# A recurrence that feeds a router: another order of TensorE's and VectorE's work within a turn

## The chip, the cores and the metric

One core of a Trainium2 chip runs the kernel. Its engines run side by side and meet at semaphores: TensorE (PE; PEld are its weight loads), VectorE (DVE), ScalarE (ACT), GpSimd (POOL) and SyncE (SP), which issues DMAs. The metric is device microseconds of a whole execution, lower is better.

## The reference, cut to what matters

The input `x` and `adj` are 128 x 128 x 128 (batch, position, feature). Two residual layers:

```python
# layer 1, on a layernorm of x
beta = einsum('bld,du->blu', seq, e_weight) / max(sum(graph, 2), EPS)
agg  = einsum('blu,blm->bmu', beta, graph)
h_t  = tanh(agg_t @ Wx + h_{t-1} @ Wh + b)        # scan over 128 positions
x    = x + ys
# layer 2, on a layernorm of x: 16 experts, each token goes to the best 2
topk_vals, topk_idx = top_k(x @ gate_w + gate_b, 2);  topk_w = softmax(topk_vals)
h    = relu(x @ w1[e] + b1[e]);  expert_out = h @ w2[e] + b2[e]
moe  = sum over the two experts of topk_w * expert_out
x    = x + layernorm(x_in + moe) * gamma + beta
```

## The kernel before, in words

The program has two blocks of instructions, and the engines leave the first one together. The first block has an aggregation stage (to about 76 us) and the **recurrent stage** (to about 271 us). The second block has two **passes** over the tokens, each expert's tokens together: the first for each token's first expert, the second for its second.

The recurrent stage works in 32 **quads** of 4 positions, that is 4 tiles of 128 tokens. Its body is written out (no loop) on all engines, each with its own order of instructions; the order below is written by hand, and nothing but it and the semaphores decides what runs when.

TensorE's `steps(q)` has four steps k = 0 to 3 for quad q, a **turn**. Each step has one matmul by `Wh` (L454) that needs the tanh of the step before, and ScalarE makes the next tanh of it (L548). Between the steps TensorE does what other quads need: `fresh(q + 1)` (L445, the input's share of the next quad), `turn_h(q - 1)` (L406, four transposes of the hidden state), `logits(q - 2)` (L424), `count(q - 4)` (L436 to L439: how many earlier tokens chose each expert) and `turn_x(q - 1)` (L414).

VectorE's turn t (`odd(t)` or `even(t)`) does for quad t - 1: `tile_a` (L616: the residual sum, needs `turn_h`, the load of `x2r` and a free slot of `st`), `tile_b` (L623, statistics) and `tile_b2` (L630). For quad t - 3 the gates: `gate_1` and `gate_2` (L690, L697: logits times rstd, plus bias), `gate_3` (L708, the eight largest), `apart` (L717), `gate_4` (L724, their indices), `gate_5` (L733: `hot`, one-hot rows that `count` reads). `gate_1` to `apart` come for two quads at once, in odd turns. For quad t - 4 the places: `place_1` (L753), `place_2` (L764), `place_3` (L769), which add up the counts and pick each token's row number. In even turns also the layernorm's inverse root, ten small operations that each need the one before (L642 to L677), and `soft_2`, `soft_3` (L741, L745) for the softmax's weights.

GpSimd then sends the quad: `send(q)` is four indirect DMAs (L224) into `rows_by_first`, each putting 128 rows of `st` at their places. `st` has 8 slots: `tokens(q)` on ScalarE (L540) and `tile_a(q)` wait until quad q - 8 has been sent.

ScalarE does, between the tanhs: `x1T_out` (L523), `tokens`, `exps` and `sums` (L529, L533: softmax), and it centres `W2` (`w2_mean`, `w2_centre`).

SyncE issues the loads of `x2r` (L258, `tiles(q)`): the one for quad q, 4 slots deep, waits for `tile_a(q - 4)`. Behind the load for quad 7 stand in SyncE's queue a filling of `rows_by_second`, `w1`, `b1` (two slow loads, L280), `gamma` and `beta`, and then the load for quad 8.

At the end of the stage VectorE makes the tables for the passes out of the last counts (L861 to L897), and SyncE starts the first pass when the tables are there and all scatters have landed. Ahead of the stage VectorE prepares the second biases (L786 to L797): `b2`, centred and split into three bf16 parts in `b2s`, which TensorE uses in the passes (L1041).

Of the kernel before, what the change touches and what calls it, by code (L numbers as in the profile page):

```python
# [9 lines left out]
ALU = mybir.AluOpType  # L10
# [26 lines left out]
def build(nc, x, adj, eW, Wx, Wh, b, gate_w, gate_b, w1, b1, w2, b2, gamma, beta, out):  # L37
# [11 lines left out]
    with ExitStack() as ctx:  # L49
# [115 lines left out]
        s_root = sem("s_root")  # L165
        s_keep = sem("s_keep")
# [215 lines left out]
        def _(pe):  # L382
# [65 lines left out]
            def steps(q, u):  # L448

                for k in range(QUAD):  # L450
# [23 lines left out]
            turn_h(NQ - 1, UN - 1)  # L474
            logits(NQ - 2, UN - 2)
            count(NQ - 4, UN - 4)
            turn_x(NQ - 1, SLOTS - 1)
            logits(NQ - 1, UN - 1)
            for n in range(3, 0, -1):
                count(NQ - n, UN - n)  # L480
# [9 lines left out]
        def _(act):  # L490
# [52 lines left out]
            def steps(q, u):  # L543
                for k in range(QUAD):
# [5 lines left out]
                    if k == 0 and beyond(q, 2):  # L550
# [30 lines left out]
            x1T_out(NQ - 2, UN - 2)  # L581
            x1T_out(NQ - 1, UN - 1)
            for p in range(NPAIR - 2, NPAIR):
                exps(p)
                sums(p)
# [5 lines left out]
        def _(dve):  # L591
# [191 lines left out]
            dve.wait_ge(r_b2, 16 * 4)  # L783

            B = 3 * NE
            link(v.memset(b2s[:, :], 0.0))  # L786
            link(v.tensor_reduce(b2m[0:B, :], b2k[0:B, :], AX_X, ALU.add))
            link(v.tensor_scalar(b2m[0:B, :], b2m[0:B, :], -1.0 / P, None, ALU.mult))
            link(v.tensor_scalar(b2k[0:B, :], b2k[0:B, :], b2m[0:B, :], None, ALU.add))
            link(v.tensor_copy(b2hi[0:B, :], b2k[0:B, :]))  # L790
            link(v.tensor_tensor(b2k[0:B, :], b2k[0:B, :], b2hi[0:B, :], ALU.subtract))
            link(v.tensor_copy(b2mid[0:B, :], b2k[0:B, :]))
            link(v.tensor_tensor(b2k[0:B, :], b2k[0:B, :], b2mid[0:B, :], ALU.subtract))
            link(v.tensor_copy(b2lo[0:B, :], b2k[0:B, :]))
            link(v.tensor_copy(b2s[0:B, :], b2lo[0:B, :]))
            link(v.tensor_copy(b2s[0:2 * NE, :], b2mid[0:2 * NE, :]))
            link(v.tensor_copy(b2s[0:NE, :], b2hi[0:NE, :]))  # L797
# [14 lines left out]
            def odd(t):  # L812
# [3 lines left out]
                one(tile_b, t - 1)  # L816
                pair(gate_1, p)
                one(tile_b2, t - 1)
                pair(gate_2, p)
                one(place_1, t - 4)  # L820
                pair(gate_3, p)
                one(place_2, t - 4)
                pair(apart, p)
                one(gate_4, t - 3)
                one(place_3, t - 4)
                one(gate_5, t - 3)

            def even(t):

                p = (t - 2) // 2  # L830
                one(tile_a, t - 1)
                one(tile_b, t - 1)
# [4 lines left out]
                one(place_1, t - 4)  # L837
                pair(root_0, p)
                pair(soft_2, p - 1)
                pair(sq_0, p)  # L840
                one(place_2, t - 4)
                pair(ag_0, p)
                pair(soft_3, p - 1)
                pair(in_0, p)
                one(place_3, t - 4)
# [51 lines left out]
            v.tensor_scalar(sti[:, :, :], si[:, :, :], float(P), None, ALU.mult).then_inc(tables, 1)  # L897

# [30 lines left out]
        with nc.Block() as block:  # L929
# [72 lines left out]
            def _(pe):  # L1002
# [4 lines left out]
                pe.wait_ge(tables, 1)  # L1007

# [246 lines left out]
```

## Time and profile before

| | us |
|---|---|
| median of the 3 runs (lowest to highest) | 694.06 (693.23 to 696.75) |
| the profiled execution | 693.63 |
| its span, first to last instruction | 691.8 |

| engine | busy us in the span | share |
|---|---|---|
| PE | 526.6 | 76% |
| DVE | 511.9 | 74% |
| ACT | 401.5 | 58% |
| POOL | 467.5 | 68% |

Mean durations (ns) of VectorE's operations in the stage: L616 `tile_a` 686, L753 `place_1` 314, L764 `place_2` 279, L769 `place_3` 270, L690 `gate_1` 272, L697 `gate_2` 257, L741 `soft_2` 192, L745 `soft_3` 165.

How to read it: the shares are means over stages with different limits. In the page's list of costliest groups GpSimd's `L224 POOL DMA_INDIRECT rows_by_first<-st` stands with 128 instructions of 984 ns and 59.3 us idle ahead of them, 36.3 of that released by nothing the profile shows (0.3 us at each). The page's part on DMA issues gives 2.8 us from issue to landing as the median of the `x2r` loads. A timeline row gives the start in the span and the duration; an idle time ahead of an instruction and what ended it stand in brackets. A "turn" of VectorE is told from one L616 to the next.

### The profile page before, as it was taken

What the parts mean: (1) busy time and instruction counts of PE and PEld (TensorE: products, weight loads), DVE (VectorE), ACT (ScalarE), POOL (GpSimd) and SP (SyncE); (2) the same over time, 40 slices, a digit from 0 to 9 for tenths busy, and PEclk for the clock granted to TensorE, in tenths of its full rate; (3) what the DMA queues carried; (4) which work ended last, traced back from release to release, by engine and by line L of the source; (5) the groups of instructions that cost most, each with busy time, mean ns of one, the idle gap of its engine ahead of it and who ended that gap; (6) DMA issues with size and microseconds to landing.
All of it is one profiled execution on the core that took longest, in us unless ns stands there. A gap on an engine that the chain in (4) does not pass through costs nothing.

```text
span 691.8 us, 17131 instructions
## 1 busy us (share of the span) xinstructions
PE 526.6 (76%) x4140; PEld 478.3 (69%) x4140; DVE 511.9 (74%) x2551; ACT 401.5 (58%) x1313; POOL 467.5 (68%) x526
## 2 busy tenths in 40 slices
PE   1766899799988610999999999400999999999920
PEld 1655677677767510999999999400899999999920
DVE  5998588799999740688888888300599999999950
ACT  2889656466655300566666666200888888888810
POOL 3666717677777773377777777773177777777775
PEclk9988899899999655899999999755999999999975
DMA  8999649533332131689876564433997667664110
GB/s 215 288 283 281 179 151 273 159 115 111 105 116 88 54 121 55 165 277 314 246 223 205 191 201 150 149 124 101 308 299 217 203 204 212 202 186 140 49 49 7
DMA packets 115093, 121.38 MB, mean 175 GB/s; under 512 B 19017, under 2 KB 99613, under 8 KB 115008
## 3 DMA queue, kind: packets, MB, share of 16 engines
q1 hardware_dynamic: 95936, 76.79, 39.8%
q0 software_dynamic: 17920, 43.03, 17.3%
q8 instruction: 36, 0.59, 0.4%
q10 hardware_dynamic: 1152, 0.56, 0.3%
q14 instruction: 49, 0.40, 0.2%
HBM read 68.67 MB, written 55.90 MB: 180 GB/s over the span
## 4 chain that ended last, share of the span: by engine, by line
PE 38%; ACT 7%; POOL 7%; issue 4%; DVE 2%; DMA 1%; SPq 1%; POOLq 0%; ACTq 0%; DVEq 0%
PE bank L1028 19%; PE bank L1044 15%; POOL rows_by_second L224 5%; ACT hs L1096 5%; PE bank L1017 3%; ACT xT L1077 3%; POOL out_dram L224 2%; PE bank L1041 2%; DMA R<-rows_by_second 1%; DVE R L1197 0%; DVE R L1165 0%; DMA rows_by_second<-R 0%; DMA R<-rows_by_first 0%; DVE R L1189 0%; DVE fst L1175 0%
## 5 line engine op out<-in xcount | busy, mean ns | idle before, releaser
L224 POOL DMA_INDIRECT out_dram<-R x144 | 143.5, 996 | 67.1 <-issue 38.4
L224 POOL DMA_INDIRECT rows_by_second<-R x144 | 146.1, 1014 | 61.4 <-issue 36.6
L1096 ACT ACTIVATE hs<-bank,wr 128x128 f32<-128x128 f32 x432 | 127.6, 368 | 86.0 <-PE bank L1028 82.4
L1044 PE MATMUL bank<-W,hs 128*128 x1152 | 175.8, 288 | 0.0
L224 POOL DMA_INDIRECT rows_by_first<-st x128 | 126.0, 984 | 59.3 <-issue 36.3
L1028 PE MATMUL bank<-xT,wr 128*128 128x128 f32 x1152 | 158.8, 282 | 7.6 <-ACT xT L1077 7.4
L1044 PEld LDWEIGHTS bank<-W,hs 128*128 128x128 f32 x1152 | 151.3, 191 | 3.5
L1028 PEld LDWEIGHTS bank<-xT,wr 128*128 128x128 f32 x1152 | 142.9, 195 | 15.1 <-ACT xT L1077 14.7
L1165 DVE SCALAR_TENSOR_TENSOR R<-bank,R 128x128 f32<-128x128 f32 x288 | 87.3, 344 | 66.1 <-PE bank L1044 62.9
L1085 ACT COPY wr<-W1b 128x258 f32 x288 | 105.1, 427 | 29.8 <-PEq L899 29.7
L1017 PE MATMUL bank<-ident,R 128*128 128x128 f32 x288 | 44.3, 277 | 68.2 <-DMA R<-rows_by_second 41.5
L1017 PEld LDWEIGHTS bank<-ident,R 128*128 128x128 f32 x288 | 34.5, 144 | 68.9 <-DMA R<-rows_by_second 41.7
L548 ACT ACTIVATE HT<-bank,bcol 128x128 f32<-128x128 f32 x128 | 47.0, 367 | 56.9 <-PE bank L454 53.4
L1077 ACT COPY xT<-bank 128x512 f32<-128x512 f32 x72 | 42.9, 596 | 47.8 <-PE bank L1017 47.8
L454 PE MATMUL bank<-HT,Wh_sb 128*128 128x128 f32 x254 | 58.9, 314 | 15.3 <-ACT HT L548 14.6
L454 PEld LDWEIGHTS bank<-HT,Wh_sb 128*128 128x128 f32 x254 | 41.0, 192 | 42.7 <-ACT HT L548 42.1
L1041 PE MATMUL bank<-b2s,sel 128*128 128x128 bf16 x288 | 63.1, 219 | 0.3 <-ACT hs L1096 0.3
L398 PE MATMUL bank<-aq,xs 128*128 128x128 f32 x256 | 43.1, 325 | 24.0 <-ACT xs L505 24.0
L1143 DVE TENSOR_SCALAR R<-R 128x128 f32<-128x128 f32 x144 | 42.1, 363 | 25.2 <-DMA R<-rows_by_first 25.2
L398 PEld LDWEIGHTS bank<-aq,xs 128*128 128x128 f32 x256 | 37.5, 228 | 29.5 <-ACT xs L505 18.0
L1154 DVE TENSOR_SCALAR hs<-bank,wr 128x128 f32<-128x128 f32 x144 | 43.6, 344 | 10.5 <-PE bank L1028 10.5
L505 ACT ACTIVATE xs<-xq,scq 128x128 f32<-128x128 f32 x128 | 40.8, 393 | 9.7 <-POOL scq L327 8.8
(137 smaller groups left out, 804.3 us busy)
## 6 DMA issues: line engine op xcount, KB each, us to landing
R<-rows_by_second SPq DMA_DIRECT2D x144, 196.0 KB
R<-rows_by_first SPq DMA_DIRECT2D x144, 68.0 KB
xq<-in_x_dram SPq DMA_DIRECT2D x32, 256.0 KB, 4.2
aq<-in_adj_dram SPq DMA_DIRECT2D x32, 256.0 KB, 4.9
x2r<-in_x_dram SPq DMA_DIRECT2D x32, 256.0 KB, 2.8
rows_by_second<-filler SPq DMA_DIRECT2D x1, 3136.0 KB, 12.0
rows_by_second<-filler SPq DMA_DIRECT2D x16, 196.0 KB
rows_by_second<-R POOLq DMA_INDIRECT x144
```

The source lines that it names most:

```text
L224: return nc.gpsimd.indirect_dma_start(dst, bass.IndirectOffsetOnAxis(ap=idx, axis=0), src, None, bounds_check=limit[n], oob_is_err=False)
L398: i = mm(ps_agg[u % 2][:, j * P:(j + 1) * P], xs[:, u % 2, j * P:(j + 1) * P], aq[:, u, j * P:(j + 1) * P], start=True, stop=True)
L454: mm(ps_rnn[u % 2][:, k * P:(k + 1) * P], Wh_sb[:, :], HT[:, h, ((k - 1) % QUAD) * P:((k - 1) % QUAD + 1) * P], start=False, stop=True, sk ...
L548: a(HT[:, u % 2, k * P:(k + 1) * P], ps_rnn[u % 2][:, k * P:(k + 1) * P], ACT.Tanh, bias=bcol[:, :]).then_inc(s_th, 1)
L1017: i = nc.tensor.transpose(ps_z[:, j * P:(j + 1) * P], R[:, u, j, C_Z:C_Y], ident[:, :])
L1028: i = mm(ps_h[c][h][:, (j % 2) * P:(j % 2 + 1) * P], wr[:, u % 2, j, c * P:(c + 1) * P], xT[:, u % 2, j * P:(j + 1) * P], start=True, stop ...
L1041: mm(o, sel[:, bass.ds(e[k], 1), :].rearrange("p o m -> p (o m)"), b2s[:, :], start=True, stop=False, skip_group_check=True)
L1044: i = mm(o, hs[:, h, c, k * P:(k + 1) * P], W2[:, bass.ds(e[k], 1), c, :].rearrange("p o f -> p (o f)"), start=False, stop=c == 1, skip_gr ...
L1077: nc.scalar.copy(xT[:, u % 2, :], ps_z[:, :]).then_inc(e_xe, 1)
L1085: i = nc.scalar.copy(wr[:, u % 2, j, :], W1b[:, bass.ds(e, 1), :].rearrange("p o f -> p (o f)"))
L1096: i = a(hs[:, h, c, k * P:(k + 1) * P], ps_h[c][h][:, k * P:(k + 1) * P], ACT.Relu, bias=wr[:, u % 2, 2 * h + k, F + c:F + c + 1])
L1165: i = v.scalar_tensor_tensor(out=y, in0=ps_o[h][:, k * P:(k + 1) * P], scalar=R[:, u, j, w:w + 1], in1=y if r else R[:, u, j, C_Z:C_Y], op ...
```

## The change

Three things are done.

1. TensorE: `turn_h` and `count` are in step 0, `logits` alone in step 1, `fresh` in step 2, `turn_x` in step 3 as before. `count` of the quads 28 and 29 moves within the end.
2. VectorE: the places (and in even turns `soft_2`, `soft_3`) stand right behind `tile_a`. In odd turns the gates follow them, `tile_b` and `tile_b2` come last. In even turns the root's ten operations come last, with nothing between them. ScalarE's `exps` and `sums` go from step 1 to step 0, `tokens` from step 0 to step 1.
3. VectorE prepares the second biases behind the tables, and TensorE waits for a new semaphore `s_b2s` ahead of the passes.

```diff
@@ TensorE, steps
-                    if k == 0 and not (isinstance(q, int) and q == NQ - 1):
+                    if k == 0 and q > 0:
+                        turn_h(q - 1, u - 1)
+                    if k == 0 and q > 3:
+                        count(q - 4, u - 4)
+                    if k == 1 and q > 1:
+                        logits(q - 2, u - 2)
+                    if k == 2 and q < NQ - 1:
                         fresh(q + 1, u + 1)
-                    if k == 1 and beyond(q, 1):
-                        turn_h(q - 1, u - 1)
-                    if k == 1 and beyond(q, 2):
-                        logits(q - 2, u - 2)
-                    if k == 2 and beyond(q, 4):
-                        count(q - 4, u - 4)
-                    if k == 3 and beyond(q, 1):
+                    if k == 3 and q > 0:
                         turn_x(q - 1, u - 1)
@@ ScalarE, steps
-                    if k == 1 and q % 2 == 0 and q > 3:
+                    if k == 0 and q % 2 == 0 and q > 3:
                         exps(q // 2 - 2)
                         sums(q // 2 - 2)
-                    if k == 0:
+                    if k == 1:
                         tokens(q, u)
@@ VectorE, odd(t), the new order
+                one(tile_a, t - 1)
+                one(place_1, t - 4)
+                pair(gate_1, p)
+                one(place_2, t - 4)
+                pair(gate_2, p)
+                one(place_3, t - 4)
+                pair(gate_3, p)
+                pair(apart, p)
+                one(gate_4, t - 3)
+                one(gate_5, t - 3)
+                one(tile_b, t - 1)
+                one(tile_b2, t - 1)
@@ VectorE, even(t), the new order
+                one(tile_a, t - 1)
+                one(place_1, t - 4)
+                pair(soft_2, p - 1)
+                one(place_2, t - 4)
+                pair(soft_3, p - 1)
+                one(place_3, t - 4)
+                one(tile_b, t - 1)
+                one(gate_4, t - 3)
+                one(tile_b2, t - 1)
+                one(gate_5, t - 3)
+                pair(tile_b3, p)
...
@@ VectorE, the second biases (12 operations, moved behind the tables; the last one)
-            link(v.tensor_copy(b2s[0:NE, :], b2hi[0:NE, :]))
+            v.tensor_copy(b2s[0:NE, :], b2hi[0:NE, :]).then_inc(s_b2s, 1)
@@ TensorE, ahead of the passes
+                pe.wait_ge(s_b2s, 1)
```

VectorE's odd turn 5 before: `st<-bank,x2r` is `tile_a`, `posr`, `picked` and the second `st<-picked` are the three places, `lgs` to `hot` the gates, `bnb` and `st<-bnb` the statistics.

```order
L616 TENSOR_TENSOR st<-bank,x2r 128x4x128
L623 BN_STATS bnb<-st 128x6 x4
L690 TENSOR_TENSOR lgs<-bank,st 128x128
L630 BN_AGGR st<-bnb 128x2 x4
L697 TENSOR_TENSOR lgs<-lgs,gb_bc 128x128
L753 TENSOR_TENSOR posr<-bank,posr 128x160
L708 MAX mx<-lgs 128x8 x8
L764 TENSOR_TENSOR picked<-posr,hot 128x128
L717 TENSOR_TENSOR dd<-mx 128x8
L724 MAX_INDEX ix<-mx,lgs 128x8 x4
L769 TENSOR_REDUCE st<-picked 128x4x2
L733 TENSOR_TENSOR hot<-ix,iota_e 128x128
```

And now:

```order
L617 TENSOR_TENSOR st<-bank,x2r 128x4x128
L754 TENSOR_TENSOR posr<-bank,posr 128x160
L691 TENSOR_TENSOR lgs<-bank,st 128x128
L765 TENSOR_TENSOR picked<-posr,hot 128x128
L698 TENSOR_TENSOR lgs<-lgs,gb_bc 128x128
L770 TENSOR_REDUCE st<-picked 128x4x2
L709 MAX mx<-lgs 128x8 x8
L718 TENSOR_TENSOR dd<-mx 128x8
L725 MAX_INDEX ix<-mx,lgs 128x8 x4
L734 TENSOR_TENSOR hot<-ix,iota_e 128x128
L624 BN_STATS bnb<-st 128x6 x4
L631 BN_AGGR st<-bnb 128x2 x4
```

The lines are one higher throughout. The third place (L769, now L770) moved from the eleventh row to the sixth, the statistics from second and fourth to the last two.

TensorE in turn 4 before, from the last matmul by `Wh` ahead of `fresh` on: `bank<-AX,Ec` is `fresh`, `ident,HT` `turn_h`, `gwc,x1T` `logits`, the rows with `hot` are `count`.

```order
L454 MATMUL bank<-HT,Wh_sb 128x128
L445 MATMUL bank<-AX,Ec 128x512
L454 MATMUL bank<-HT,Wh_sb 128x128
L406 MATMUL bank<-ident,HT 128x128 x4
L424 MATMUL bank<-gwc,x1T 128x16 x4
L454 MATMUL bank<-HT,Wh_sb 128x128
L436 MATMUL bank<-hot,ones 128x160
L437 MATMUL bank<-hot,tri 128x128
L439 MATMUL bank<-hot,ones 128x96
L439 MATMUL bank<-hot,ones 128x64
L439 MATMUL bank<-hot,ones 128x32
```

And now, from the first matmul by `Wh` of turn 4 on:

```order
L455 MATMUL bank<-HT,Wh_sb 128x128
L407 MATMUL bank<-ident,HT 128x128 x4
L437 MATMUL bank<-hot,ones 128x160
L438 MATMUL bank<-hot,tri 128x128
L440 MATMUL bank<-hot,ones 128x96
L440 MATMUL bank<-hot,ones 128x64
L440 MATMUL bank<-hot,ones 128x32
L455 MATMUL bank<-HT,Wh_sb 128x128
L425 MATMUL bank<-gwc,x1T 128x16 x4
L455 MATMUL bank<-HT,Wh_sb 128x128
L446 MATMUL bank<-AX,Ec 128x512
```

`turn_h` and `count` now follow turn 4's first matmul by `Wh`, `logits` its second and `fresh` its third.

## Rows read from the trace of the kernel before

**Rows 1.** The chain that ended last, to 275 us: start, us, what.

```profile
271.10 0.06 issue
```

**Rows 2.** Timeline of GpSimd: start, us, instruction, [idle before, releaser].

```profile
100.89 1.25 POOL L224 DMA_INDIRECT rows_by_first<-st  x1 [18.63 <-ACT st L540]
...
128.90 0.97 POOL L224 DMA_INDIRECT rows_by_first<-st  x1 [2.29 <-DVE st L769]
...
266.59 0.97 POOL L224 DMA_INDIRECT rows_by_first<-st  x1 [0.31 <-issue]
```

**Rows 3.** Timeline of VectorE, turns 3 and 4.

```profile
93.00 0.27 DVE L690 TENSOR_TENSOR lgs<-bank,st 128x128 f32<-128x128 f32 x1
...
95.31 0.29 DVE L733 TENSOR_TENSOR hot<-ix,iota_e 128x128 bf16<-128x128 uint32 x1
96.01 0.69 DVE L616 TENSOR_TENSOR st<-bank,x2r 128x512 f32<-128x512 f32 x1 [0.40 <-PE bank L406]
...
99.62 0.28 DVE L769 TENSOR_REDUCE st<-picked 128x8 int32<-128x128 f32 x1
```

**Rows 4.** Timeline of VectorE, turn 9.

```profile
123.64 0.69 DVE L616 TENSOR_TENSOR st<-bank,x2r 128x512 f32<-128x512 f32 x1 [4.66 <-DMA x2r<-in_x_dram]
...
127.82 0.27 DVE L769 TENSOR_REDUCE st<-picked 128x8 int32<-128x128 f32 x1
```

**Rows 5.** Timeline of SyncE's DMA issues.

```profile
84.47 12.58 SPq L258 DMA_DIRECT2D x2r<-in_x_dram  x4
...
118.97 0.95 SPq L258 DMA_DIRECT2D x2r<-in_x_dram  x2
```

**Rows 6.** Timeline of TensorE and ScalarE, turn 3.

```profile
91.28 0.96 PE L424 MATMUL bank<-gwc,x1T 128*128 128x16 f32 x8
...
90.29 0.58 ACT L523 COPY x1T<-bank 128x512 f32<-128x512 f32 x1
```

**Rows 7.** Timeline of VectorE, a pair of turns in the middle of the stage.

```profile
151.71 0.69 DVE L616 TENSOR_TENSOR st<-bank,x2r 128x512 f32<-128x512 f32 x1
...
158.59 0.17 DVE L642 TENSOR_SCALAR ve<-st 128x8 f32<-128x8 f32 x1
...
160.77 0.69 DVE L616 TENSOR_TENSOR st<-bank,x2r 128x512 f32<-128x512 f32 x1
```

**Rows 8.** Timeline of VectorE, turn 2, without places.

```profile
87.68 0.87 DVE L623 BATCH_NORM_STATS2 bnb<-st 128x6 f32<-128x128 f32 x4
88.66 0.38 DVE L630 BATCH_NORM_AGGREGATE st<-bnb 128x2 f32<-128x6 f32 x4
89.07 0.17 DVE L642 TENSOR_SCALAR ve<-st 128x8 f32<-128x8 f32 x1
...
90.89 0.17 DVE L677 SCALAR_TENSOR_TENSOR st<-root_a,root_y 128x8 f32<-128x8 f32 x1
```

**Rows 9.** Timeline of VectorE and GpSimd, the second biases.

```profile
76.67 0.11 DVE L786 MEMSET b2s<- 128x64 uint32 x1 [8.09 <-DMA W<-in_L_ffn_w_dram]
...
78.28 1.97 DVE L791 TENSOR_TENSOR b2k<-b2k,b2hi 48x128 f32<-48x128 f32 x1
...
82.37 0.28 DVE L793 TENSOR_TENSOR b2k<-b2k,b2mid 48x128 f32<-48x128 f32 x1
...
83.37 0.18 DVE L797 COPY b2s<-b2hi 16x128 bf16<-16x128 bf16 x1
...
75.90 6.36 POOL L371 TENSOR_SCALAR_AFFINE_SELECT sel<-sel 128x2048 bf16<-128x2048 bf16 x3 [0.16 <-POOL sel L367]
```

**Rows 10.** Timeline of VectorE at the stage's end.

```profile
245.07 0.17 DVE L861 CAST padi<-posr 1x16 int32<-1x16 f32 x1
...
251.87 0.50 DVE L897 TENSOR_SCALAR sti<-si 1x296 int32<-1x296 int32 x1
```

**Rows 11.** Windows at the stall: us, busy by engine, PEclk, DMA, GB/s.

```profile
121.00:126.00 5.00, 1.62 (x7) 1.62 (x8) 2.15 (x11) 0.36 (x2) 3.78 (x5) 0.58 0.85 274
126.00:131.00 5.00, 4.75 (x28) 3.59 (x28) 4.37 (x37) 2.42 (x10) 2.41 (x3) 0.73 0.32 95
```

More of the change, by code:

```diff
@@ L474, in _ @@
             turn_h(NQ - 1, UN - 1)
+            count(NQ - 4, UN - 4)
             logits(NQ - 2, UN - 2)
-            count(NQ - 4, UN - 4)
             turn_x(NQ - 1, SLOTS - 1)
+            count(NQ - 3, UN - 3)
             logits(NQ - 1, UN - 1)
-            for n in range(3, 0, -1):
+            for n in range(2, 0, -1):
                 count(NQ - n, UN - n)
@@ L549, in steps @@
                       bias=bcol[:, :]).then_inc(s_th, 1)
-                    if k == 0 and beyond(q, 2):
+                    if k == 0 and q > 1:
                         x1T_out(q - 2, u - 2)
-                    if k == 1 and q % 2 == 0 and q > 3:
+                    if k == 0 and q % 2 == 0 and q > 3:
                         exps(q // 2 - 2)
                         sums(q // 2 - 2)
-                    if k == 0:
+                    if k == 1:
                         tokens(q, u)
@@ L815, in odd @@
                 one(tile_a, t - 1)
-                one(tile_b, t - 1)
+                one(place_1, t - 4)
                 pair(gate_1, p)
-                one(tile_b2, t - 1)
+                one(place_2, t - 4)
                 pair(gate_2, p)
-                one(place_1, t - 4)
+                one(place_3, t - 4)
                 pair(gate_3, p)
-                one(place_2, t - 4)
                 pair(apart, p)
                 one(gate_4, t - 3)
-                one(place_3, t - 4)
                 one(gate_5, t - 3)
+                one(tile_b, t - 1)
+                one(tile_b2, t - 1)
             def even(t):
@@ L836, in even @@
                 pair(tile_b3, p)
-                one(place_1, t - 4)
                 pair(root_0, p)
-                pair(soft_2, p - 1)
                 pair(sq_0, p)
-                one(place_2, t - 4)
                 pair(ag_0, p)
-                pair(soft_3, p - 1)
                 pair(in_0, p)
-                one(place_3, t - 4)
                 pair(ou_0, p)
@@ L897, in _ @@
             v.tensor_scalar(sti[:, :, :], si[:, :, :], float(P), None, ALU.mult).then_inc(tables, 1)
+            dve.wait_ge(r_b2, 16 * 4)
+            B = 3 * NE
+            link(v.memset(b2s[:, :], 0.0))
+            link(v.tensor_reduce(b2m[0:B, :], b2k[0:B, :], AX_X, ALU.add))
+            link(v.tensor_scalar(b2m[0:B, :], b2m[0:B, :], -1.0 / P, None, ALU.mult))
+            link(v.tensor_scalar(b2k[0:B, :], b2k[0:B, :], b2m[0:B, :], None, ALU.add))
+            link(v.tensor_copy(b2hi[0:B, :], b2k[0:B, :]))
+            link(v.tensor_tensor(b2k[0:B, :], b2k[0:B, :], b2hi[0:B, :], ALU.subtract))
+            link(v.tensor_copy(b2mid[0:B, :], b2k[0:B, :]))
+            link(v.tensor_tensor(b2k[0:B, :], b2k[0:B, :], b2mid[0:B, :], ALU.subtract))
+            link(v.tensor_copy(b2lo[0:B, :], b2k[0:B, :]))
+            link(v.tensor_copy(b2s[0:B, :], b2lo[0:B, :]))
+            link(v.tensor_copy(b2s[0:2 * NE, :], b2mid[0:2 * NE, :]))
+            v.tensor_copy(b2s[0:NE, :], b2hi[0:NE, :]).then_inc(s_b2s, 1)
         front.close()
```

17 lines of the change are left out of this document (2 added, 15 removed).

## The prediction

> **What bounds the kernel now.** I read three views, in this order. First the chain that ended last, in order of time: it reaches back only to the start of the first pass, and its oldest step is SyncE leaving its waits at 271.10 us [rows 1]. From there on nothing is edited, so the change is worth what it moves that moment, one for one. Second GpSimd's timeline, because SyncE waits there for the 128 scatters into `rows_by_first` (4 for each of the 32 quads). They begin at 100.89, the last begins at 266.59, and behind the first all but one start 0.30 us after the one before has ended: the row at 128.90 alone has 2.29 us of idle time ahead of it, released by VectorE's L769 [rows 2]. From 128.90 (the 21st) to 266.59 (the 128th) there are 107 intervals in 137.69 us: 1.287 us each, 5.15 us a quad, 10.29 us a pair of quads. Third VectorE in the middle of the stage: a pair of turns (odd and even) takes it 160.77 - 151.71 = 9.06 us [rows 7]. So the stage is bound by GpSimd issuing scatters, and TensorE, ScalarE and VectorE run ahead of it by up to 8 quads. Only the time at which scatters begin after the last stall counts, that is quad 5's at 128.90, 137.7 us ahead of the last.
>
> **What sets quad 5's scatter.** It waits for `place_3(5)` (127.82), in VectorE's turn 9. That turn begins with `tile_a(8)` at 123.64, after 4.66 us idle for the DMA of `x2r` [rows 4]. That load is issued by SyncE at 118.97, behind two slow loads of `b1`, and they stand behind the load for quad 7, whose issue waited until `tile_a(3)` was done: the four issues from 84.47 on take until 97.09 [rows 5], and `tile_a(3)` is at 96.01 [rows 3]. Hence two terms: how much earlier `tile_a(3)` is, and how much sooner after `tile_a(8)` the places come.
>
> **Term 1, the places inside turn 9.** Before, L769 starts 127.82 - 123.64 = 4.18 us after `tile_a(8)`. Now `tile_a` (0.69), `place_1` (0.32), `gate_1` (0.27), `place_2` (0.28) and `gate_2` (0.26) stand ahead of it. The full durations come to 1.82; consecutive operations that do not wait for each other overlap by about 0.1 each, so 1.4. Gain 2.75 us (2.35 at full durations, 2.9 if the overlap were larger).
>
> **Term 2, `tile_a(3)`.** In turn 3, `gate_1(0)` needs the logits of quad 1. Before, TensorE made them at 91.28 for 0.96 behind four transposes, and VectorE reached L690 at 93.00, behind `tile_b` [rows 3, 6]. Now the transposes are in step 0, and ScalarE's copy of quad 1 (90.29 to 90.87 before, some 0.2 sooner now, as TensorE's turns without counts lose the long step) is what the logits wait for: 90.75 to 91.7, `gate_1(0)` at 91.8. The gates to L733 took 95.31 - 93.00 = 2.31 with a `tile_b2` between them, 2.1 without. Then `tile_b` and `tile_b2`, which now stand last: 88.66 - 87.68 = 0.98 from one to the other [rows 8], 0.2 ahead and 0.3 behind. `tile_a(3)` at 91.8 + 2.1 + 0.2 + 0.98 + 0.3 = 95.4 against 96.01: 0.6 us. Bounds: 0 (VectorE ends turn 3 where it did) and 1.5 (the transposes of quad 3 would be ready by some 94.5). I take 0.6.
>
> **The first scatter** comes much earlier, `place_3(0)` from 99.62 to about 96.6, so the first scatter from 100.89 to some 97.9. That is worth nothing by itself: it leaves quad 5's stall at 1.6 us instead of 2.0, because quad 5 still waits for the load.
>
> **What is added: VectorE's turns grow.** In an even turn the ten dependent operations of the root were filled with the five of `place` and `soft`. Bare, they take 90.89 - 89.07 = 1.82 from first to last start [rows 8], plus 0.11; filled, they took 160.77 - 158.59 = 2.18 [rows 7]. So the five cost 0.25 in the gaps; in a row of their own, partly waiting for each other, about 0.8: +0.55. In an odd turn `tile_b2` now waits 0.2 for `tile_b` and `gate_5` 0.1 for `gate_4`: +0.3. A pair: 9.06 + 0.85 = 9.9 us. Bounds: 9.06, and 10.6 if the five cost their full durations (0.32, 0.20, 0.28, 0.17, 0.28 = 1.25) and as much again as 0.3 is exposed. GpSimd needs 10.29, so 9.9 stays hidden by 0.4 a pair.
>
> **Waits that move on TensorE and ScalarE.** `count` in step 0 waits for `hot`, written some 1.2 to 1.8 us before VectorE's turn ends; behind it stand the remaining steps, some 4.6 us until the next `turn_h`, which VectorE wants a whole turn later. Slack 1.8 us. `exps` in step 0 waits for `dd`, written earlier than `hot` in the same odd turn, so it never waits longer than TensorE does there. The logits, next to no transposes, lose one long step of four. All at nothing; if that slack were gone it would lengthen VectorE's turns, the same danger as above. No DMA is added, removed or moved past another.
>
> **The second biases.** Their twelve operations ran from 76.67, when the weights landed, to 83.55, and two took 2 us [rows 9]. At the front their going only lets `tile_a(0)` start at some 82 instead of 83.75, which is in term 2. At the end they stand behind the tables. VectorE's first end operation was at 245.07 and the tables were written from 251.87 to 252.37 [rows 10]: 7.3 us. Now turn 9 starts at 123.0, twelve pairs of 9.9 make 241.8, the three short last turns some 6.5: 248, tables at 255.5. Then the biases, 3.2 us (the twelve at the pace of the undisturbed ones) to 6.9: 262.4 at most, while GpSimd ends at 267.56 - 3.4 = 264.2. Hidden by 2 us at least, since SyncE and the other engines pass into the next block only when all are done. VectorE is thus late next.
>
> For the two slow operations the row at 78.28 shows 1.97 us for a subtraction of 48 x 128 with GpSimd at work from 75.90 to 82.26, and at 82.37 the same form takes 0.28. The Trainium skill, GPSIMD Engine Reference, section Architecture and the table ahead of it, says that GpSimd's port into SBUF is shared with VectorE and that two SBUF inputs contend. By that rule the biases would stay near 6.9 us beside the scatters; yet `tile_a` and L764 show no such loss beside scatters in this trace (0.69 us for `tile_a` both at 96.01 and at 123.64), and the sum is the same by both.
>
> **Sum.** 2.75 + 0.6 = 3.35 us, say 3.4, off the profiled execution, 693.63 us (its span 691.8 and 1.8 around it): 690.2. The median of the runs shown is 694.06, 0.43 above; the new median may stand anywhere between as much and nothing above its profile, so 690.4.
>
> **The rivals.**
> A second way, more gain: the stall of quad 5 goes altogether, for instance as the `x2r` load lands sooner. For: it took 4.6 us from issue to use against a median of some 3 elsewhere, beside the weights' traffic. Against: it is queued behind the same loads. It gives up to 1.6 more: 688.8.
>
> A third, less gain: `tile_a(3)` is no earlier, or TensorE comes late after the stall, when its granted clock is 0.58 [rows 11] (between its levels of 1.2 and 2.4 GHz), as turn 10 already waits on it. Or VectorE's end comes into sight (next rival) in part. 691.5 to 693.
>
> A fourth, slower: VectorE ends last. Its last work, tables and biases, ends at 262.4 + 12 (p - 9.9) for a pair of p us. It passes GpSimd's 264.2 at p = 10.05, the old end 267.56 at 10.33 and costs over 3.5 us from 10.62 on. With p = 10.8 it ends at 273.2, +5.6: 699. For: the bound above is 10.6 and everything moved to the end stands in this queue. Against: 9.06 is measured, and the additions are waits of a tenth or two each.
>
> A fifth, that it does not do what it says: TensorE loses its clock. The row of the stall shows 0.58 with 1.62 of 5 us busy [rows 11]. If the clock stayed at 1.2 GHz, TensorE, which at 0.73 is busy 4.75 of 5 us while it catches up, would take over 5.15 us a turn and the loss would be tens of us. The Trainium skill, TensorE: Matmul & The Clock Gate, section on the clock gate, says that activity releases the throttle and that idleness brings it back. Here the stall gets shorter and the work per turn stays, so by that rule too the clock comes back.
>
> **Chances.** Forecast (about 3.4 us) 0.55; more gain 0.14; less gain 0.22; slower by VectorE 0.07; clock 0.02. A difference under 0.5% (3.47 us of 694.06) can hardly be told from none. The forecast lies on this very bound, so its 0.55 is split: 0.32 faster, 0.23 same. With all of more gain, faster is 0.46; with less gain, same is 0.45; slower 0.09. The likeliest case alone spans 689.5 to 691.3. The range reaches into both neighbours: 688.3 to 694.2.
>
> **What would show it.** Right: the first scatter at 97.9 or so; L769 of quad 5 some 1.4 us after its `tile_a`, which is at 123.0; one stall of 1.6 us ahead of the 21st scatter at about 125.5 and none later; VectorE's pair at 9.9; the last scatter at 263.2; SyncE leaving at 267.7; both passes as long as before. Wrong: idle time on GpSimd after the 21st scatter released by L769 (the pair is over 10.29); the biases' last copy after the last scatter; a clock under 1.00 in the middle of the stage; L616 of quad 8 not waiting for a DMA.

## The result, and the profile of the changed kernel

| | before | changed |
|---|---|---|
| median, us | 694.06 | 691.52 |
| lowest to highest | 692.38 to 697.73 | 689.30 to 693.12 |
| runs | 19 | 19 |
| profiled execution: time / span | 693.63 / 691.8 | 692.11 / 690.3 |

The ratio is 0.9959, 95% interval 0.9946 to 0.9972: some 2.5 to 2.8 us less, where 3.4 were forecast (693.63 to 690.2, given as 690.4). A second comparison of the same two kernels, made later, gave 691.64 against 693.19, 0.9977 [0.9962, 0.9993]. The kernel is faster by 0.2 to 0.4%, which lies under the 0.5% that the prediction took as its bound. Neither interval reaches 1, so there is a gain; its size is less sure, 2.5 to 2.8 us in one comparison and 1.6 in the other.

The page of the changed kernel, busy time of each engine and the granted clock of TensorE in 40 slices:

```profile
span 690.3 us, 17131 instructions
...
PE 530.7 (77%) x4140; PEld 478.7 (69%) x4140; DVE 516.5 (75%) x2551; ACT 401.3 (58%) x1313; POOL 467.3 (68%) x526
...
PEclk9988899999999755899999999855899999999975
```

Nothing of this page shows the gain: the busy times are those of before within 1%, as work was only moved. It is read at the places that the prediction named. First the chain that ended last (start, us, what), its oldest step, against [rows 1]:

```profile
268.74 0.06 issue
```

SyncE leaves 2.36 us earlier than at 271.10. What follows took 690.3 - 268.74 = 421.56 us, before 691.8 - 271.10 = 420.70: 0.86 longer. -2.36 + 0.86 = -1.50, the difference of the two spans. Then GpSimd's scatters, against [rows 2] (start, us, instruction, [idle before, releaser]):

```profile
98.64 1.25 POOL L225 DMA_INDIRECT rows_by_first<-st  x1 [16.34 <-DVE st L770]
...
126.77 0.97 POOL L225 DMA_INDIRECT rows_by_first<-st  x1 [2.43 <-DVE st L770]
...
264.22 0.97 POOL L225 DMA_INDIRECT rows_by_first<-st  x1 [0.30 <-issue]
```

As before one row alone has more than 0.34 of idle time ahead of it, that of quad 5, now at 126.77 instead of 128.90. The 107 intervals behind it take 137.45 us instead of 137.69. VectorE in turns 3 and 9, against [rows 3, 4]:

```profile
92.44 0.29 DVE L691 TENSOR_TENSOR lgs<-bank,st 128x128 f32<-128x128 f32 x1 [0.93 <-PE bank L425]
...
96.10 0.66 DVE L617 TENSOR_TENSOR st<-bank,x2r 128x512 f32<-128x512 f32 x1
...
124.24 0.69 DVE L617 TENSOR_TENSOR st<-bank,x2r 128x512 f32<-128x512 f32 x1 [3.03 <-DMA x2r<-in_x_dram]
...
125.68 0.28 DVE L770 TENSOR_REDUCE st<-picked 128x8 int32<-128x128 f32 x1
```

The places of quad 5 (L770) come 1.44 us after `tile_a(8)` (L617) instead of 4.18. But `tile_a(3)` is at 96.10 and `tile_a(8)` at 124.24, both a little later than before (96.01 and 123.64). The rows that say why are the first `tanh` of the stage on ScalarE and, on SyncE, the two slow loads of `b1` and the load of quad 8 behind them. Of before (its load of quad 8 is at 118.97), then of the changed kernel:

```profile
77.60 0.37 ACT L548 ACTIVATE HT<-bank,bcol 128x128 f32<-128x128 f32 x1 [1.22 <-PE bank L445]
...
101.27 15.19 SPq L280 DMA_DIRECT2D W1b<-in_L_ffn_b_dram  x2
```

```profile
78.13 0.37 ACT L550 ACTIVATE HT<-bank,bcol 128x128 f32<-128x128 f32 x1 [1.22 <-PE bank L446]
...
101.21 15.93 SPq L281 DMA_DIRECT2D W1b<-in_L_ffn_b_dram  x2
...
119.46 2.08 SPq L259 DMA_DIRECT2D x2r<-in_x_dram  x4
```

This execution began the stage 0.53 us later, ahead of anything that was edited. In the thirteen executions of all the kernels here that `tanh` lies between 76.9 and 80.4. Counted from it, `tile_a(3)` is at 17.97 instead of 18.41. From `tile_a(3)` to `tile_a(8)` it then took 28.14 instead of 27.63, the loads of `b1` 0.74 longer.

### The profile page after: what moved, and what is told of

It is laid out like the page before. It is cut to its first block, busy times and chain, and to the rows that moved or that the text cites. A ratio compares the mean times of both kernels' runs of the same rounds, so it can differ in the third digit from the quotient of the medians.

```text
span 690.3 us, 17131 instructions
## 1 busy us (share of the span) xinstructions
PE 530.7 (77%) x4140; PEld 478.7 (69%) x4140; DVE 516.5 (75%) x2551; ACT 401.3 (58%) x1313; POOL 467.3 (68%) x526
## 4 chain that ended last, share of the span: by engine, by line
PE 38%; ACT 8%; POOL 7%; issue 4%; DVE 2%; DMA 1%; SPq 1%; POOLq 0%; ACTq 0%; DVEq 0%
PE bank L1031 19%; PE bank L1047 15%; ACT hs L1099 5%; POOL rows_by_second L225 5%; PE bank L1020 3%; ACT xT L1080 3%; POOL out_dram L225 2%; PE bank L1044 2%; DMA R<-rows_by_second 0%; DVE R L1200 0%; DVE R L1168 0%; DMA rows_by_second<-R 0%; DMA R<-rows_by_first 0%; DVE R L1192 0%; DVE fst L1178 0%
```

## The experiments

Each profiled execution is read by the same numbers. t0 is the first `tanh`; "a3" is `tile_a(3)` from t0 on; "a3 to a8" goes to `tile_a(8)`; "a8 to last" goes on to the last scatter's start; "t0 to last" is all of it. The last column is the rest of the span from where SyncE leaves. The ratio is that of medians, to the kernel before on the same chip.

| kernel | t0 | a3 | a3 to a8 | a8 to last | t0 to last | rest | ratio [95%] |
|---|---|---|---|---|---|---|---|
| before | 77.60 | 18.41 | 27.63 | 142.95 | 188.99 | 420.7 | 1 |
| changed | 78.13 | 17.97 | 28.14 | 139.98 | 186.09 | 421.6 | 0.9959 [0.9946, 0.9972] |
| changed, again | 77.72 | 17.97 | 27.41 | 139.98 | 185.36 | 421.2 | 0.9977 [0.9962, 0.9993] |
| VectorE's order alone | 76.86 | 19.49 | 27.38 | 143.20 | 190.07 | 420.1 | 1.0004 [0.9982, 1.0025] |
| TensorE's and ScalarE's alone | 76.94 | 18.00 | 26.20 | 144.79 | 188.99 | 421.6 | 0.9986 [0.9963, 1.0008] |
| biases at the end alone | 77.17 | 18.41 | 27.48 | 142.73 | 188.62 | 421.7 | 0.9997 [0.9978, 1.0016] |
| changed, counts in step 2 | 78.01 | 17.97 | 28.41 | 140.87 | 187.25 | 420.6 | 0.9982 [0.9963, 1.0002] |
| changed, `turn_h` in step 1 | 78.87 | 18.46 | 27.84 | 142.61 | 188.91 | 421.3 | 1.0032 [1.0006, 1.0057] |
| changed, VectorE slowed | 80.42 | 20.35 | 28.33 | 145.49 | 194.17 | 421.1 | 1.0051 [1.0031, 1.0070] |
| changed, VectorE's end late | 78.23 | 17.96 | 28.15 | 141.79 | 187.90 | 420.3 | 1.0112 [1.0079, 1.0145] |
| changed, `b1` first | 77.18 | 19.33 | 24.96 | 141.17 | 185.46 | 420.9 | 0.9932 [0.9907, 0.9957] |
| changed, `b1` behind quad 4 | 79.26 | 17.96 | 25.04 | 141.09 | 184.09 | 420.8 | 0.9929 [0.9903, 0.9955] |
| before, `b1` behind quad 4 | 79.63 | 18.40 | 22.92 | 144.80 | 186.12 | 421.1 | 0.9977 [0.9955, 0.9999] |

Three rows have an "a3" over 19. In those three TensorE's granted clock was under 1.00 when the stage began (0.90 and 0.76 in 77 to 82 and 82 to 87 us for VectorE's order alone, 0.50 and 0.55 for VectorE slowed, 0.66 and 1.00 for `b1` first), and in the other ten it was 1.00 in both windows. So that column is not to be put down to the edit alone in those rows.

### The parts, one at a time

VectorE's new order with everything else as before:

```
 def odd(t):   tile_a, place_1, gate_1, place_2, gate_2, place_3, ...
 def even(t):  tile_a, place_1, soft_2, place_2, soft_3, place_3, ...
 (TensorE, ScalarE and the biases as before)
```

> VectorE's new order alone; TensorE, ScalarE and the second biases as before. Theory A (the gain is the place of L769 behind the awaited tile_a(8)): L769 of quad 5 comes 1.4 us after its tile_a instead of 4.18, tile_a(8) itself stays near 123.6, the last scatter and the time are 2.3 to 2.8 us earlier than before. Theory B (the gain comes from TensorE's counts in step 0, which let the scatters start sooner): under 1 us, as place_1 then waits for counts that come in step 2. Theory C (no part does it alone, VectorE's longer turns starve GpSimd without the new TensorE order): no gain or slower, with further stalls ahead of scatters.

Its median is 693.78, no gain at all. GpSimd's scatters, and what VectorE waited for from 130 to 260 us (us in total, times, longest):

```profile
126.26 0.97 POOL L224 DMA_INDIRECT rows_by_first<-st  x1 [0.92 <-DVE st L769]
...
157.84 0.97 POOL L224 DMA_INDIRECT rows_by_first<-st  x1 [0.62 <-issue]
...
249.06 0.98 POOL L224 DMA_INDIRECT rows_by_first<-st  x1 [1.68 <-issue]
...
266.93 0.97 POOL L224 DMA_INDIRECT rows_by_first<-st  x1 [0.30 <-issue]
```

```profile
DVE posr L753 <- PE bank L439: 4.5, 7, 0.8
DVE st L741 <- ACT den L533: 2.0, 1, 2.0
```

The stall of quad 5 is as short as hoped for, 0.92, but eight others follow where there were none, six of 0.36 to 0.63 and two of 1.24 and 1.68 near the end. The six small ones go with VectorE waiting for the counts (L439): places that stand first need them at the start of a turn, and TensorE made them in its step 2. Over the usual 0.30 each they come to 1.7 us. The two large ones come to 2.3 and are another matter: in the turn ahead of the 1.24, `soft_2`, which now stands ahead of `place_2`, waited 2.04 us for ScalarE's sums (L533), and the 1.68 behind it was released by nothing that the profile shows. From `tile_a(8)` to the last scatter it took 143.20, before 142.95.

TensorE's and ScalarE's new order with VectorE's of before:

```
+                    if k == 0 and q > 0: turn_h(q - 1, u - 1)
+                    if k == 0 and q > 3: count(q - 4, u - 4)
+                    if k == 1 and q > 1: logits(q - 2, u - 2)
+                    if k == 2 and q < NQ - 1: fresh(q + 1, u + 1)
 (and exps, sums, tokens of ScalarE; VectorE's order and biases as before)
```

> TensorE's and ScalarE's new order alone; VectorE's order and the second biases as before. Theory A: L769 of quad 5 still comes 4.2 us after tile_a(8), only tile_a(3) can be sooner: 0 to 0.8 us faster, best guess 0.4. Theory B: at least 1.5 us faster.

The median is 693.34. From t0 to the last scatter it took 188.99, to the hundredth what it took before, in another way: `tile_a(8)` came soon (26.20 after `tile_a(3)`), and then there was a second stall. A window behind the first stall (us, busy by engine, PEclk, DMA share, GB/s), then VectorE's turn 10 and the scatter that it held up:

```profile
126.00:131.00 5.00, 5.00 (x21) 3.97 (x20) 4.44 (x33) 1.11 (x5) 3.68 (x4) 0.50 0.36 108
```

```profile
133.48 0.69 DVE L616 TENSOR_TENSOR st<-bank,x2r 128x512 f32<-128x512 f32 x1 [2.84 <-PE bank L406]
...
138.73 0.97 POOL L224 DMA_INDIRECT rows_by_first<-st  x1 [2.40 <-DVE st L769]
```

TensorE was at its lower level, 1.2 GHz (0.50), busy all the time, and VectorE waited 2.84 us for its transposes.

The biases at the end, nothing else:

```
-            dve.wait_ge(r_b2, 16 * 4)      (and the twelve operations, ahead of the turns)
+            dve.wait_ge(r_b2, 16 * 4)      (behind the tables), then_inc(s_b2s, 1)
+                pe.wait_ge(s_b2s, 1)
```

> Only the preparation of the second biases moved behind the tables. Theory A: tile_a(0) starts 0.7 us sooner at most, tile_a(1) to tile_a(3) still wait for TensorE's transposes, so no difference (within 0.3 us). Rival: VectorE's start sets the stage, 1 us faster or more.

693.12, 0.9997: nothing. `tile_a(0)` starts at 82.66, but `tile_a(3)` is 18.41 after t0, exactly as before, because the turns that follow wait for TensorE. So by the ratios the parts alone make +0.3, -1.0 and -0.2 us of 694, where the whole made -2.8 and -1.6. The interval of the second comparison overlaps those of the parts. In the traces it is 139.98 from `tile_a(8)` to the last scatter against 142.7 to 144.8 for each part alone, of which the 144.8 holds the stall at half clock just shown. So the gain needs VectorE's order and something of TensorE's and ScalarE's; which of their moves, these three runs don't say.

### Which move on TensorE matters

```
-                    if k == 0 and q > 3:
-                        count(q - 4, u - 4)
+                    if k == 2 and q > 3:
+                        count(q - 4, u - 4)      (ahead of fresh)
```

> The changed kernel with count moved back from step 0 to step 2 (ahead of fresh). Theory F, from the run of VectorE's order alone: with the places right behind tile_a VectorE waits for a count in step 2 whenever TensorE is late (its clock at half for some us), and GpSimd starves. From tile_a(8) to the last scatter 142 to 143.3 us, as in that run (143.2), against 139.98 in the changed kernel: 2 to 3 us slower than the changed kernel. Rival G (what starved GpSimd there was logits and transposes in one step, not the count): 140 us as in the changed kernel, and its time.

```
-                    if k == 0 and q > 0:
-                        turn_h(q - 1, u - 1)
+                    if k == 1 and q > 0:
+                        turn_h(q - 1, u - 1)      (ahead of logits; the counts alone in step 0)
```

> The changed kernel with turn_h moved back from step 0 to step 1 (ahead of logits), count alone in step 0. Theory K: in the run of VectorE's order alone it was the long step 1 (transposes and logits, 1.55 us) that put TensorE's count and transposes behind VectorE and starved GpSimd in every second pair of turns. Then VectorE's turns show waits for L407 here, from tile_a(8) to the last scatter 142 to 143 us (changed kernel 139.98 and, with the clock at half behind the stall, 141.79) and the median is 1.5 to 3 us above the changed kernel's. Rival L: only count in step 2 together with fresh in step 0 does it: 140 to 141.8 and the changed kernel's time within 0.7 us.

With the counts back in step 2 the stage takes 140.87 - 139.98 = 0.89 us more, not the 2 to 3 that one theory wanted, and all of it is one second stall, 0.84 over the usual. It came with TensorE at 0.50:

```profile
126.00:131.00 5.00, 5.00 (x25) 4.35 (x24) 4.34 (x33) 2.33 (x9) 3.17 (x4) 0.50 0.34 97
```

```profile
137.96 0.97 POOL L225 DMA_INDIRECT rows_by_first<-st  x1 [1.14 <-DVE st L770]
```

The unaltered order at half clock lost more than that (1.8 us, below), and the ratio, 0.9982 [0.9963, 1.0002], overlaps both of the changed kernel. So no run here shows that the counts must be in step 0: with `turn_h` ahead of them the places do as well, as far as these runs can tell, with the counts in step 2. `turn_h` back in step 1 costs more: 142.61 - 139.98 = 2.63, and the kernel becomes slower than before, by 3.3 us against the changed kernel on the same chip (694.97 and 691.64). The size was as its first theory had it, but it came otherwise than that said, in two places behind the first stall (0.65 at 133.15 and 2.94 at 140.88) and not in every second pair of turns. A window of that kernel, then turn 10 and the scatter behind it:

```profile
131.00:136.00 5.00, 5.00 (x18) 3.96 (x19) 4.69 (x33) 1.31 (x5) 3.43 (x5) 0.50 0.33 100
```

```profile
138.35 0.69 DVE L617 TENSOR_TENSOR st<-bank,x2r 128x512 f32<-128x512 f32 x1 [2.25 <-PE bank L407]
...
140.88 0.97 POOL L225 DMA_INDIRECT rows_by_first<-st  x1 [2.94 <-DVE st L770]
```

Again TensorE is at 0.50 behind the stall and VectorE waits for the transposes. Behind 141 us a pair of turns takes 10.0 and no scatter is late. The medians show that this order is slower, so of TensorE's moves `turn_h` in step 0 is the one whose worth is shown; `fresh` in step 2 and ScalarE's moves were not tried by themselves. Whether it is so because it brings such a turn more often, or because it bears it worse, one trace of it can't say, for the next two experiments show that the same order can meet it or not.

### The same kernel again

The changed kernel, unaltered, with a profile of its own.

> The changed kernel unaltered, for another profiled execution beside the others of this call. The time from the stage's first tanh to tile_a(3) 17.97 us again (18.41 before), L770 of quad 5 1.44 us behind tile_a(8) again, tile_a(8) 28.1 to 28.4 behind tile_a(3) if that loss of 0.5 us belongs to the new order, 27.5 if it was chance. Last scatter 140 to 142 us behind tile_a(8): 140 if TensorE's granted clock is at 0.75 or more from 3 to 8 us behind tile_a(8), 142 if it is at 0.5.

VectorE's turn 9, the scatters, and a window:

```profile
123.10 0.69 DVE L617 TENSOR_TENSOR st<-bank,x2r 128x512 f32<-128x512 f32 x1 [2.39 <-DMA x2r<-in_x_dram]
...
125.63 0.97 POOL L225 DMA_INDIRECT rows_by_first<-st  x1 [1.72 <-DVE st L770]
...
263.08 0.97 POOL L225 DMA_INDIRECT rows_by_first<-st  x1 [0.30 <-issue]
```

```profile
126.00:131.00 5.00, 4.26 (x31) 3.31 (x31) 4.86 (x36) 2.43 (x10) 3.78 (x5) 1.00 0.36 101
```

This execution is the one that was forecast: `tile_a(8)` at 123.10 (forecast 123.0), one stall of 1.72 (1.6 over the usual 0.30 was said, it is 1.42), the last scatter at 263.08 (263.2), SyncE leaving at 267.59 (267.7). What repeats to the hundredth between the two executions is t0 to `tile_a(3)`, 17.97, and `tile_a(8)` to the last scatter, 139.98. What doesn't is t0, the way of the `x2r` load from 95.69 or 96.10 on, and the clock.

### How near the next bound is

VectorE made slower by a `memset` in each turn:

```
+                if t < NQ:
+                    v.memset(junk[:, 0, :], 0.0)      (128x384, behind even(t); the same behind odd(t + 1))
```

> The changed kernel with one memset of 128x384 more behind each of VectorE's turns 0 to 31. If VectorE's pair p passes GpSimd's 10.29 us, the quads 5 to 29 are paced by VectorE: last scatter later by 12 x (p - 10.29), so 3 us for p = 10.55, and idle time of GpSimd ahead of the first scatter of most quads. If p stays under 10.29, no difference, whatever VectorE's share of busy time. Rival: the changed kernel already loses in the middle, then even a small addition costs in full, 12 x (p - 9.9).

A pair of turns took 10.67 us. GpSimd's scatters, first of the stall and then of a quad in each pair:

```profile
131.63 0.97 POOL L226 DMA_INDIRECT rows_by_first<-st  x1 [2.14 <-DVE st L771]
...
153.14 0.97 POOL L226 DMA_INDIRECT rows_by_first<-st  x1 [0.77 <-DVE st L771]
...
163.81 0.97 POOL L226 DMA_INDIRECT rows_by_first<-st  x1 [0.77 <-DVE st L771]
```

0.77 is 0.47 over the usual 0.30, and comes back every 10.67 us: GpSimd's own pair is thus 10.20 us, and `tile_a(8)` to the last scatter takes 145.49 - 139.98 = 5.5 longer, 0.46 for each of twelve pairs. The first theory makes 12 x (10.67 - 10.29) = 4.6 of this pair, its rival 9.2. This is what idle time looks like once VectorE bounds the stage, and the changed kernel, at 9.9, has none of it. The median of 697.6 is 0.5% over before; the profiled execution stood at 702.04, as its stage also began late (t0 80.42).

VectorE's end made late, 24 chained `memset`s of 128x512 behind the biases:

```
+            for k in range(24):
+                link(v.memset(junk[:, k % 2, :], 0.0))
```

> The changed kernel with 24 chained memsets of 128x512 behind the second biases, so that VectorE ends its first block 7 to 14 us after 261.6, that is after GpSimd (265.2). Theory H (all engines leave the block together, and the 3.5 us between GpSimd's end and SyncE's leave are waited for by the block's end too): SyncE leaves 3.5 us after VectorE's end. Theory I (the 3.5 us are the landing of the last scatter, which only SyncE waits for): SyncE leaves within 1 us of VectorE's end, so VectorE has 2.5 us more cover than GpSimd.

The last scatter and the last `memset`, and in the chain SyncE:

```profile
266.13 0.97 POOL L226 DMA_INDIRECT rows_by_first<-st  x1 [0.31 <-issue]
...
281.25 0.48 DVE L902 MEMSET junk<- 128x512 f32 x1 [0.17 <-DVE junk L902]
```

```profile
282.18 0.06 issue
```

SyncE leaves 0.45 us after VectorE's end at 281.73. In the changed kernel it leaves 268.74 - 265.19 = 3.55 us after the last scatter has ended on GpSimd, and VectorE ended long before. So the end of VectorE costs 0.45, the end of GpSimd 3.55, and VectorE does not pay the latter. The second theory named the landing of the last scatter as what the 3.55 are. That is not so. Its landing is recorded in three traces; in that of the biases at the end, where the scatter started at 265.79, the part on DMA issues has, at the end of the row, the us from start to landing:

```profile
rows_by_first<-st POOLq DMA_INDIRECT x1, 2.3
```

It had landed at 268.1, and SyncE left at 270.31. In all three the landing is 1.3 us behind the scatter's end and SyncE leaves 2.2 us behind the landing. And the time from the scatter's end to SyncE's leaving is 3.54 or 3.55 in each of the twelve executions in which GpSimd ended last. What those last 2.2 us are stays open; they go with GpSimd's end and not with the data. In the window from 126 to 131 this execution had this, and a second stall of 2.30 at 139.07:

```profile
126.00:131.00 5.00, 3.56 (x22) 3.31 (x21) 4.83 (x36) 1.80 (x6) 3.22 (x4) 0.53 0.36 96
```

The order of the stage is the changed kernel's to the last instruction, and its "a8 to last" is 141.79 instead of 139.98.

### Taking the stall away

The two loads of `b1` stand ahead of quad 8's load and should be the cause of quad 5's stall in both kernels. They are moved ahead of quad 4's load (first), or behind it (shown):

```
             for u in range(UN):
                 tiles(UN + u, u)
+                if u == 0:
+                    for c in range(2):
+                        sp.dma_start(W1b[:, :, F + c], b1...).then_inc(r_w, 16)
-            (the same two, behind the load of the weights)
```

> The changed kernel with SyncE's two slow b1 loads moved ahead of the x2r loads of quads 4 to 7, so that the load for quad 8 is issued near 103 instead of 119.5. Theory A (quad 5's scatter waits only for that load): tile_a(8) waits for no DMA, GpSimd's stall ahead of the 21st scatter goes and the end of the stage comes 2.1 us sooner: 2.1 us less than the changed kernel, 4.6 to 5 less than the kernel before. Rival D (VectorE's longer turns, 9.9 us a pair, keep GpSimd waiting now and then): under 1 us less than the changed kernel. Rival E: the b1 loads beside W2's delay the start of the stage and take the gain back.

> The changed kernel with the two b1 loads right behind the x2r load of quad 4 (about 84 to 99 us) instead of ahead of it. Theory A as before: no wait for x2r(8), no stall of GpSimd, from the first scatter to the last 127 x 1.285 = 163.2 us against 165.6 in the changed kernel: 2 us less than it. The run with b1 first gave 163.6, but its stage started with TensorE's clock at 0.69 to 0.74, which may be chance. If that loss came from the b1 loads beside W2's, it is absent here: median 689 to 689.6. If it was chance, both versions have the same median within 0.5.

> The kernel before with the two b1 loads right behind the x2r load of quad 4. Theory A: its stall of 2 us goes as well; the first scatter stays near 100.9, from it to the last 163.5 us: 2 us less than the kernel before, and 2.2 to 2.8 more than the changed kernel with the same move, as the first scatter is now what counts. Rival: the x2r wait hides something else, no gain.

Scatters and `tile_a(8)` of the changed kernel with `b1` behind quad 4:

```profile
99.75 1.25 POOL L225 DMA_INDIRECT rows_by_first<-st  x1 [15.72 <-DVE st L771]
...
122.26 0.69 DVE L618 TENSOR_TENSOR st<-bank,x2r 128x512 f32<-128x512 f32 x1
...
263.35 0.97 POOL L225 DMA_INDIRECT rows_by_first<-st  x1 [0.30 <-issue]
```

`tile_a(8)` waits for nothing, and from the first scatter to the last it takes 163.60 us, where the changed kernel took 264.22 - 98.64 = 165.58. SyncE's issues in the same execution:

```profile
84.80 2.28 SPq L280 DMA_DIRECT2D W1b<-in_L_ffn_b_dram  x2
...
102.69 8.53 SPq L285 DMA_DIRECT2D gm_bc<-in_L_ffn_gamma_dram  x1
```

The two loads now hold the queue for 2.28 us, and what they held it for before appears in part at a later issue, without a wait of `tile_a(8)` behind it. So the loads of `b1` in their old place were the cause of the stall. Both places give the same, medians of 689.77 and 689.55, ratios of 0.9932 and 0.9929: about 4.8 us less than before and, by the ratios, 2 to 3 us less than the changed kernel. In the kernel before, the same move gives 0.9977 (162.83 from first to last scatter, 692.53). Without a stall the first scatter counts: from t0 on it starts at 102.92 - 79.63 = 23.29 there and at 99.75 - 79.26 = 20.49 with the change, 2.80 sooner, of which the slightly slower pace behind it takes 0.77 back, so the last scatter is 2.03 sooner. By the ratios the change is worth 0.9977 - 0.9929, 3.3 us, though the two were measured on different chips. The changed kernel with `b1` moved beats both kernels.

## Why the prediction was right, and where it was not

The median of 691.52 lies in the range of 688.3 to 694.2, and so does the old median of 694.06: the range alone could not have missed on "no change". The likeliest case by itself spanned 689.5 to 691.3, and the median lies just outside of it, at the edge of the third rival's 691.5 to 693. So the judgement has to go by the steps.

**What bounds the kernel** held. The last scatter moved by 2.37 and SyncE by 2.36, one for one, and the part behind it has nothing to do with the change: its length was between 420.1 and 421.7 in thirteen executions, and the 0.86 by which it is longer in the profile of the changed kernel is within that.

**Term 1**, forecast 2.75, is 2.74: 4.18 became 1.44, and 123.10 to 124.54 in the second execution gives 1.44 again. An overlap of 0.1 for each operation was the right size.

**Term 2 is the step that failed.** Forecast: `tile_a(3)` 0.6 sooner, and with it the `x2r` load. Measured on the absolute clock: 0.09 later, and `tile_a(8)` 0.60 later. Three things stand in it.
- The sum for turn 3 was nearly right: from t0 on, 17.97 against 18.41 is 0.44, and five executions of this order have it within 0.01. The missing 0.16 is mostly the logits, 1.06 instead of 0.96: `gate_1(0)` at 92.44 is 91.91 on the clock of before, forecast 91.8, and the rest of the turn took 3.66 instead of 3.6.
- The start of the stage moved by 0.53 on its own. The prediction took a start for fixed that wanders by up to 3.6 us between executions.
- From `tile_a(3)` to `tile_a(8)` the old 27.63 was carried over as a constant. It was 28.14 and then 27.41 in two executions of the same kernel, 26.2 to 28.4 over those kernels in which `b1` stands where it did.

So term 2 is worth 0.44 where the chain behind it keeps still, and in the profiled execution can't be seen at all. There the third rival's first condition held, "`tile_a(3)` is no earlier", though by chance of the start and not by the order. Put together for the profiled pair: 0.53 (start) - 0.44 + 0.51 (chain) - 2.74 - 0.24 (pace of the scatters) = -2.38, measured -2.37.

**First scatter and stall.** 98.64 instead of 97.9: 0.53 of it is the start, 0.16 is term 2. The idle time ahead of quad 5 was 2.13 over the usual 0.30, forecast 1.6. The difference of 0.5 is the 0.51 of the chain. That the earlier first scatter is worth nothing by itself was right as long as the stall exists, and wrong once `b1` is moved.

**VectorE's pair**, forecast 9.9. Two turns of it:

```profile
183.79 0.69 DVE L617 TENSOR_TENSOR st<-bank,x2r 128x512 f32<-128x512 f32 x1
...
188.43 0.66 DVE L617 TENSOR_TENSOR st<-bank,x2r 128x512 f32<-128x512 f32 x1
...
193.68 0.69 DVE L617 TENSOR_TENSOR st<-bank,x2r 128x512 f32<-128x512 f32 x1
```

4.64 + 5.25 = 9.89, and no scatter is late behind it. The fourth rival (10.05 and more) did not come. The experiment put its onset at 10.20, where the prediction had 10.05 from the end's side and 10.29 from the scatters'.

**Waits on TensorE**, costed at nothing. They are there, and cost nothing. Waits of TensorE from 100 to 272 us (us in total, times, longest):

```profile
PEld bank L437 <- DVE hot L734: 26.7, 27, 2.8
```

Each of 27 turns now waits about 1 us for `hot`. Up to 242 us no such wait is over 1.7, within the slack of 1.8; the longest (2.8) and one of 2.1 come in the last turns, where no scatter is late.

**The clock.** "A clock under 1.00 in the middle of the stage" was given as a sign of being wrong. It came and harmed nothing:

```profile
126.00:131.00 5.00, 4.58 (x30) 3.70 (x29) 4.83 (x36) 2.36 (x9) 3.32 (x4) 0.75 0.42 102
146.00:151.00 5.00, 3.99 (x24) 2.72 (x23) 4.83 (x36) 2.36 (x9) 3.87 (x4) 0.80 0.40 119
```

With 0.75 behind the stall and 0.80 at 146 us, and with 1.00 in the second execution, it took the same 139.98. With 0.53 and 0.50 in the windows from 126 and 131 us (VectorE's end late) the stage took 1.8 longer. This is the third rival, less gain, in part: TensorE late after the stall. It is in the changed kernel too, in some of its executions. How many, the traces can't say, since each is of one execution. The Trainium skill, TensorE: Matmul & The Clock Gate, section on the clock gate, has the clock throttled by default, released by activity, with two levels and a monitor that runs free of the kernel's start. The trace agrees on the levels, 0.50 and 1.00 in stretches of 3 us. On the drop it agrees behind the stall, where TensorE had been busy for 2.20 of 5 us; the second drop of the changed kernel, 0.50 from 149 to 152 us, came behind 3 us in which it was busy for 1.99. That the free-running monitor is why equal orders get different clocks would fit, and no run here tells it from another cause.

**The biases** were hidden, and the cover was mis-sized, on the safe side. Forecast were tables at 255.5, an end at 262.4 at most and a cover of 2 us. VectorE's end in the changed kernel:

```profile
258.18 0.30 DVE L883 TENSOR_SCALAR sti<-si 1x296 int32<-1x296 int32 x1
...
259.65 0.28 DVE L893 TENSOR_TENSOR b2k<-b2k,b2hi 48x128 f32<-48x128 f32 x1
...
261.41 0.18 DVE L899 COPY b2s<-b2hi 16x128 bf16<-16x128 bf16 x1
```

The end was at 261.59. The tables were 3 us later than forecast, 1.2 of it the later `tile_a(8)`, and the biases quick: 3.15 us from 258.44 on. The cover was counted to the scatters' end, but VectorE need only be done 0.45 ahead of SyncE's leaving: 268.74 - 0.45 - 261.59 = 6.7 us. Had the biases taken 6.9 us, as beside the select of GpSimd, they would have been hidden as well, with 3 us left. They did not: the subtraction that took 1.97 beside the select [rows 9] took 0.28 beside scatters. The Trainium skill, GPSIMD Engine Reference, section Specifications, has GpSimd contend with instructions of VectorE that have two SBUF inputs. This subtraction is one, and beside scatters the trace shows no cost; `tile_a`, which the prediction named for the same point, takes one of its inputs from a PSUM bank and is no case of it.

**What is still open.** The stage is 2.9 and 3.6 us shorter in the two profiled executions, the medians are 2.5 and 1.6 lower. Second stalls by the clock, 1.8 us where one was seen in this order, would explain part of it if they come in some of the executions. That is argued and not shown: a stall is only seen in a trace, and of this order, with the first stall in place, there are three. Nor is it known why t0 wanders.

## What to carry to other kernels

When an engine that issues transfers bounds a stage, find the last stall of its queue and count what comes sooner from there; moves ahead of that stall are worth nothing until it is gone, and then they are worth their full size. A consumer's operations moved to the front of its turn can gain nothing while what they wait for stays where it was: VectorE's new order alone brought nothing. Which of the producer's moves it needs has to be tried one by one: here it was `turn_h` without which the order was slower, and not the counts, which had seemed the obvious partner. Before adding up terms of half a microsecond, take the start of the stage and the length of each chain from more than one execution, and measure from a mark inside the stage instead of from the span's start.

## What the runs showed of the hardware

- The same order of instructions was met by different granted clocks of TensorE after a gap: 0.75, 1.00 and 0.53 in the window 126 to 131 us, with the stage 0, 0 and 1.8 us longer. In a kernel of another order a turn at 0.50 went with a wait of 2.84 us of VectorE.
- SyncE's queue is held by the two loads of `b1` for 15.19, 15.93 and 15.74 us (the last in the second execution) when they stand together behind the weights. Behind quad 4's load both are issued in 2.28 us.
- A scatter on GpSimd is 0.97 us and 0.30 to the next. After the last one's end it takes 3.54 or 3.55 us until SyncE leaves, though the scatter has landed after 1.3 us where a trace records it. After VectorE's end it takes 0.45.
